# Message passing on a graph: the gathered rows are added on VectorE instead of on TensorE

## The chip, the cores and the metric

The kernel runs on one core of a Trainium2 chip. The metric is the device time of one execution in microseconds (us). Five engines run their own instruction streams and meet through semaphores: TensorE (PE in the profile; its weight loads are PEld), VectorE (DVE), ScalarE (ACT), GpSimd (POOL) and SyncE (SP).

## The reference

A graph has 6250 nodes with 256 features each and 100000 edges, sorted by their destination; every edge has 64 features of its own. All is fp32. Three rounds follow one another, and each takes, for every node, the maximum over its incoming edges:

```python
# round 0
theta_x = (x[dst] - x[src]) @ theta_w.T + theta_b
e = relu(theta_x + x[src] @ phi_w.T + phi_b)
x = layernorm(x + segment_max(e, dst))        # 0 where a node has no edge

# rounds 1 and 2
hv = x @ W_in + b_in
for W, b in ((W_u0, b_u0), (W_u1, b_u1)):
    m = relu(concatenate([hv[src], edge_attr], axis=-1) @ W + b)
    hv = where(has_in, segment_max(m, dst) + hv, hv)

return layernorm(x + relu(hv @ W_ro + b_ro))
```

## The kernel before

**Tables of nodes.** Ahead of each round the kernel multiplies all nodes' features by that round's node weights and writes the products to a table in HBM, 6250 rows of 256 fp32 (1 KB). A message is then a row of the table, gathered by the edge's source; in rounds 1 and 2 the product of the edge's 64 features with the lower part of `W` (`w_e`) is added to it. The bias, the relu and the node's own part are applied after the maximum.

**Steps and pairs.** The edges lie on 128 partitions. Each partition has a run of 782 consecutive edges (`STEPS`), so step t of a round handles 128 edges, one on each partition. Two steps make a pair, and a round has 391 pairs (`GROUPS`; `GS` is 2). One fp32 pair is 128 x 512, which is one PSUM bank.

**Four engines pass the pairs on.** In the steady part of a round:

- GpSimd, in `gather_edges` (L575 to L592), issues one indirect DMA per step (L590), which fetches 128 rows of the table into a slot of `gath`, a ring in SBUF of 38 slots, that is 19 pairs. Before the first step of a pair it waits (L580) until the pair that had that slot 19 pairs earlier has been used: the semaphore is `group_summed`. A landed gather raises `gathered[i]` (`slot_filled(s)`), one semaphore for each of the 19 places.
- TensorE, in `messages` (L856 to L872), writes the edge features' product of the pair to a bank of `edge_ps` (L867, `he_sb` times `w_e`), waits in `wait_rows` for the two gathers of the pair, and adds the gathered rows to the bank with a product by the identity (L869). The last one raises `group_summed`. There are six banks in rounds 1 and 2 and three in round 0 (`EDGE_BANKS`); before TensorE writes to a bank it waits (L862, L840 in round 0) for VectorE's `state_done` of the pair six (three) earlier. In round 0, `first_rows` has the identity product alone (L846), since round 0 has no edge features. Every eight pairs TensorE also makes one tile of the node products (`back`, L762), which ScalarE takes out of PSUM (L660).
- VectorE, in `edge_maxima` (L399 to L423), waits for `group_summed` and for each of the two steps takes `hist[s] = max(hist[s-1] + lift, edges)` with `edges` in PSUM (L415), where `lift` is 0 inside a node's run and a very low number where a new node begins. `hist` is a ring of 24 steps in SBUF. The second one of a pair raises `state_done`. In round 0 VectorE also works out where the runs end (`pick_rows`, `find_ends`).
- SyncE stores `hist` to HBM (`runs`) in chunks of eight steps (L529).

**Ends of rounds.** Then runs that go over from one partition to the next are joined, `gather_maxima` (L605 to L619) fetches each node's last row by 49 indirect DMAs (L617), and VectorE and ScalarE make the new node features, the layernorm among them (L450: two operands in SBUF; L473: one in PSUM and one in SBUF). After that the next round's table is made. The orders of all engines are written out by hand; each queue runs its instructions in that order.

Of the kernel before, what the change touches and what calls it, by code (L numbers as in the profile page):

```python
# [5 lines left out]
P = 128  # L6
NODES, EDGES, D, ED = 6250, 100000, 256, 64
# [6 lines left out]
GS = 2  # L14
GROUPS = STEPS // GS

G, H = 38, 24
# [6 lines left out]
NHE = 4  # L24
# [13 lines left out]
SPILL, SPILL_TILE = 12, 32  # L38
# [10 lines left out]
def gnn_kernel(nc, a):  # L49
# [10 lines left out]
    flat = lambda t: t.rearrange("p k f -> p (k f)")  # L60

    ctx = ExitStack()
    with ctx:
        def sb(name, shape, dt=f32):
            return ctx.enter_context(nc.sbuf_tensor(name, shape, dt))

        def sem(name):
            return ctx.enter_context(nc.semaphore(name))
# [5 lines left out]
        he_sb = sb("he_sb", [P, NHE, HC // 2 * P])  # L74
# [16 lines left out]
        w_e = [sb(f"w_e{r}", [P, 2 * D]) for r in range(2)]  # L91
# [4 lines left out]
        ident = sb("ident", [P, P])  # L96
# [59 lines left out]
        edge_bank = lambda r, t: edge_ps[:, t // 2 % EDGE_BANKS[r], :]  # L156
# [22 lines left out]
        group_summed = sem("group_summed")  # L179
        state_done = sem("state_done")  # L180
# [36 lines left out]
        def groups_to(s):  # L217
            return s // STRIDE * GROUPS + min(s % STRIDE // GS + 1, GROUPS)

        def real(t):  # L220
            return t < STEPS

        def in_spill(s):
            return G <= s < RAW

        def ring_place(s):
            return s if s < G else s - SPILL

        def pairs_in_slot(s):
            at = ring_place(s) // 2  # L230
            steps = [2 * q if 2 * q < G else 2 * q + SPILL for q in range(at % (G // 2), at + 1, G // 2)]
            return sum(real(step % STRIDE) for step in steps)

        def slot_filled(s):
            return gathered[ring_place(s) % G // 2]

        def edge_rows(s):
            if in_spill(s):
                return spill[:, s - G:s - G + 2, :]
            at = ring_place(s) % G  # L240
            return gath[:, at:at + 2, :]
# [5 lines left out]
        def all_written(sems, n):  # L247
            return [(sems[b], 16 * uses(n, b)) for b in range(UNIT_BUFS)]
# [42 lines left out]
        def _(dve):  # L291
            V = nc.vector
# [106 lines left out]
            def edge_maxima(r):  # L399
                for t in range(STEPS):  # L400
                    s = r * STRIDE + t
                    if s == 0:
                        for written, n in all_written(staged_written, 1):
                            dve.wait_ge(written, n)
                    if r == 0 and t == WEIGHTS_AT:
                        weights_and_biases()
                    if r == 0 and t % BODY == 0:
                        pick_rows(col_no[:, :])
                    if s % SC == 0 and s >= H:
                        dve.wait_ge(stored[s // SC % NS], 16 * stores(s // SC - NS))  # L410
                    if s % GS == 0:
                        dve.wait_ge(group_summed, groups_to(s))
                    V.drain()  # L413
                    edges = edge_bank(r, t)[:, t % 2 * D:(t % 2 + 1) * D]
                    state = V.scalar_tensor_tensor(hist[:, s % H, :], hist[:, (s - 1) % H, :], lift[:, t:t + 1], edges,  # L415
                                                   ALU.add, ALU.max)
                    if s % GS == GS - 1:
                        state.then_inc(state_done, 1)
                    if r == 0 and t % BODY == BODY // 2 - 1:
                        i = t // BODY  # L420
                        find_ends(i + 1, node_no[:, 0:1], end_row[:, i:i + 1], float(P))
                        if i == EARLY_TURNS:
                            bias_columns()  # L423
# [141 lines left out]
        def _(pool):  # L565
# [9 lines left out]
            def gather_edges(r):  # L575
                for t in range(STEPS):
                    s = r * STRIDE + t
                    if s % GS == 0 and s >= RAW:
                        before = ring_place(s) - G
                        pool.wait_ge(group_summed, groups_to(before if before < G else before + SPILL))  # L580
                    if s == RAW:
                        pool.wait_ge(edges_loaded, 16 * len(edge_loads))
                        for written, n in all_written(staged_written, 1):
                            pool.wait_ge(written, n)
                    if in_spill(s):
                        pool.indirect_dma_start(spill[:, s - G, :], None, a["x"],
                                                bass.IndirectOffsetOnAxis(src_sb[:, t:t + 1], 0)
                                                ).then_inc(spilled[(s - G) // 2], 16)
                    else:
                        pool.indirect_dma_start(gath[:, ring_place(s) % G, :], None, a["x"] if s < RAW else tables[r],  # L590
                                                bass.IndirectOffsetOnAxis(src_sb[:, t:t + 1], 0)
                                                ).then_inc(slot_filled(s), 16)  # L592
# [163 lines left out]
        def _(pe):  # L756
            T = nc.tensor
# [72 lines left out]
            def wait_rows(s):  # L830
                pe.wait_ge(slot_filled(s), 2 * 16 * pairs_in_slot(s))
# [24 lines left out]
            def messages(r):  # L856
                for g in range(GROUPS):
                    c = (r - 1) * HE_CHUNKS + g * GS // HC
                    if g * GS % HC == 0:
                        pe.wait_ge(he_loaded[c % NHE], 16 * (c // NHE + 1))  # L860
                    if g * GS >= 2 * EDGE_BANKS[r]:
                        pe.wait_ge(state_done, r * GROUPS + g - 2 * EDGE_BANKS[r] // GS + 1)  # L862
                    for t in range(g * GS, (g + 1) * GS, 2):
                        s = r * STRIDE + t
                        bank = edge_bank(r, t)
                        at = s % HC // 2 * P
                        T.matmul(bank, he_sb[:, c % NHE, at:at + P], w_e[r - 1][:, :], start=True, stop=False)  # L867
                        wait_rows(s)
                        last = T.matmul(bank, ident[:, :], flat(edge_rows(s)), start=False, stop=True)  # L869
                    last.then_inc(group_summed, 1)  # L870
                    if g % (BODY // GS) == BODY // GS // 4:
                        back(r * TILES + g // (BODY // GS))  # L872
# [19 lines left out]
            for r in range(ROUNDS):  # L892
# [9 lines left out]
                at = (r * STRIDE + STEPS - 1) % H  # L902
                for h in range(KH):
                    last = T.transpose(join_ps[0][:, h * P:(h + 1) * P], hist[:, at, h * P:(h + 1) * P], ident[:, :])
                last.then_inc(fix_turned, 1)
                pe.wait_ge(fix_scanned, KH * (r + 1))
                for h in range(KH):
                    last = T.transpose(join_ps[1][:, h * P:(h + 1) * P], fix_T[:, h, :], ident[:, :])
# [51 lines left out]
```

## Time and profile before

| | us |
|---|---|
| three runs | 3832.66, 3833.77, 3840.45 |
| median | 3833.77 |
| the profiled execution, its own time | 3835.5 |
| span of the profiled execution | 3833.7 |
| stretch of round 0's edges in it | 109 to 1220 |
| stretch of round 1's edges | 1332 to 2472 |
| stretch of round 2's edges | 2569 to 3718 |

The profile is one execution, recorded by the hardware profiler. Its page gives busy times, waits and chains; the trace behind it can be asked for single instructions, for waits by engine and for stretches. TensorE is busy for 2668.0 us of the span (70%), GpSimd for 2380.7 us (62%), VectorE for 1456.0 us (38%) and ScalarE for 200.3 us (5%). The mean granted TensorE clock is 0.826 of full speed. In the answers, "A <- B" names what ended A's wait. "remote" stands where the profile found no event of an engine or DMA just before the end of the wait ("another core or an unknown queue" on the page), and "issue" where the engine waited for nothing that the profile shows.

### The profile page before, as it was taken

The numbers are of one execution on the slowest core, as the hardware profiler recorded it, in microseconds if no ns is written. First come the engines' busy times: TensorE is split into PE (matmuls) and PEld (weight loads), VectorE is DVE, ScalarE is ACT, GpSimd is POOL, SyncE is SP. The second block draws the span as 40 slices with busy tenths as digits, with TensorE's granted clock in tenths as the row PEclk, the third lists the DMA queues.
The fourth block names the chain that finished last, engine by engine and source line by source line (L and its number), as shares of the span: only waits on it lengthen the run. The fifth ranks groups of instructions, "written<-read, shape, count | busy, mean of one in ns | idle before, by whom it ended". The sixth has DMA issues, their size and how long they took to land.

```text
span 3833.7 us, 24361 instructions
## 1 busy us (share of the span) xinstructions
PE 2668.0 (70%) x6466; PEld 1268.6 (33%) x6466; DVE 1456.0 (38%) x3424; ACT 200.3 (5%) x447; POOL 2380.7 (62%) x2508
## 2 busy tenths in 40 slices
PE   4865555556565757776777777675777787887866
PEld 3632222222222523332333333352333333333334
DVE  0454444444455513333333333322333333332336
ACT  1100000000000500000000000010000000000004
POOL 5456666666664466666666666456666666666644
PEclk7977777777777878898888889887998988888888
DMA  5545555555554646666656666565666665666643
GB/s 199 181 151 185 191 201 196 199 189 191 182 184 155 205 151 223 206 222 206 223 196 215 210 227 215 180 224 165 215 221 216 229 224 199 221 223 208 235 164 124
DMA packets 261239, 762.06 MB, mean 199 GB/s; under 512 B 54675, under 2 KB 107774, under 8 KB 224622
## 3 DMA queue, kind: packets, MB, share of 16 engines
q0 software_dynamic: 120048, 327.78, 28.5%
q1 hardware_dynamic: 87678, 353.79, 23.2%
q10 hardware_dynamic: 53376, 78.93, 6.7%
q8 instruction: 54, 0.88, 0.1%
q14 instruction: 83, 0.68, 0.1%
HBM read 413.88 MB, written 346.40 MB: 198 GB/s over the span
## 4 chain that ended last, share of the span: by engine, by line
PE 46%; another core or an unknown queue 26%; DVE 14%; issue 9%; DVEq 2%; ACT 1%; DMA 1%; POOL 1%; ACTq 0%; SPq 0%; POOLq 0%
PE edge_ps L869 16%; PE edge_ps L867 15%; DVE hist L415 11%; PE edge_ps L846 6%; PE edge_ps L762 4%; PE side_ps L762 2%; PE edge_ps L770 1%; DVEq L413 1%; DVE junk L346 1%; DVEq L345 1%; ACT x_sb L702 0%; DVE hist L450 0%; PE side_ps L880 0%; PE edge_ps L880 0%
## 5 line engine op out<-in xcount | busy, mean ns | idle before, releaser
L590 POOL DMA_INDIRECT gath<-table,src_sb x2296 | 2179.7, 949 | 1216.9 <-issue 619.3
L415 DVE SCALAR_TENSOR_TENSOR hist<-hist,lift,edge_ps 128x256 f32<-128x256 f32 x2346 | 1126.5, 480 | 2077.3 <-remote 1060.8
L867 PE MATMUL edge_ps<-w_e,he_sb 128*128 128x512 f32 x1564 | 932.7, 681 | 531.0 <-DVE hist L415 366.3
L869 PE MATMUL edge_ps<-gath,ident 128*128 128x512 f32 x1564 | 894.6, 654 | 28.8 <-issue 15.9
L846 PE MATMUL edge_ps<-gath,ident 128*128 128x512 f32 x732 | 499.6, 810 | 375.0 <-DVE hist L415 303.9
L867 PEld LDWEIGHTS edge_ps<-w_e,he_sb 128*128 128x128 f32 x1564 | 310.1, 213 | 998.0 <-issue 638.1
L869 PEld LDWEIGHTS edge_ps<-gath,ident 128*128 128x128 f32 x1564 | 331.5, 213 | 467.3 <-issue 447.7
L846 PEld LDWEIGHTS edge_ps<-gath,ident 128*128 128x128 f32 x732 | 163.5, 247 | 644.2 <-DVE hist L415 437.5
L660 ACT COPY hv_sb<-side_ps 128x256 f32<-128x256 f32 x147 | 54.8, 373 | 3265.0 <-remote 2574.1
L617 POOL DMA_INDIRECT gath<-runs,end_row x147 | 144.9, 986 | 76.8 <-issue 41.7
L770 PE MATMUL edge_ps<-dst_f,onehot 128*128 128x512 f32 x200 | 89.7, 577 | 30.3 <-DVE onehot L338 18.4
L762 PE MATMUL edge_ps<-x_sb,hv_sb 128*128 128x256 f32 x196 | 50.6, 425 | 53.8 <-issue 28.7
L770 PEld LDWEIGHTS edge_ps<-dst_f,onehot 128*128 128x128 f32 x200 | 42.1, 222 | 100.6 <-issue 70.3
L762 PE MATMUL edge_ps<-w_ro,hist 128*128 128x256 f32 x196 | 53.1, 417 | 27.4 <-ACT hist L689 14.7
L599 POOL DMA_INDIRECT fix_rows<-runs,fix_from x3 | 2.8, 946 | 100.1 <-DMA runs<-hist 100.1
L762 PE MATMUL edge_ps<-w_n,hist 128*128 128x256 f32 x196 | 53.5, 423 | 15.8 <-ACT hist L689 10.9
L762 PEld LDWEIGHTS edge_ps<-x_sb,hv_sb 128*128 128x128 f32 x196 | 41.8, 216 | 62.1 <-issue 29.8
L762 PE MATMUL edge_ps<-x_sb,back_T 128*128 128x256 f32 x200 | 51.0, 401 | 7.0 <-ACT back_T L715 5.7
L762 PE MATMUL edge_ps<-w_in_n,hist 128*128 128x256 f32 x196 | 52.7, 400 | 0.0
L346 DVE TENSOR_SCALAR_CACHE_REDUCE junk<-edge_ps,node_no 128x782 f32<-128x782 f32 x49 | 50.6, 1032 | 4.5
L762 PE MATMUL side_ps<-w_theta,hv_sb 128*128 128x256 f32 x196 | 51.2, 386 | 0.0
L762 PEld LDWEIGHTS edge_ps<-w_ro,hist 128*128 128x128 f32 x196 | 38.2, 205 | 37.5 <-ACT hist L689 18.7
(136 smaller groups left out, 1154.9 us busy)
## 6 DMA issues: line engine op xcount, KB each, us to landing
runs<-hist SPq DMA_DIRECT2D x285, 1024.0 KB
he_sb<-in_he ACTq DMA_DIRECT2D x194, 256.0 KB
gath<-table,src_sb POOLq DMA_INDIRECT x2296
table<-hist SPq DMA_DIRECT2D x72, 256.0 KB
back_T<-x1T ACTq DMA_DIRECT2D x98, 128.0 KB
runs<-hist SPq DMA_DIRECT2D x33, 256.0 KB
x_sb<-in_x SPq DMA_DIRECT2D x49, 128.0 KB
back_T<-msgT ACTq DMA_DIRECT2D x49, 128.0 KB
```

Source lines behind the costliest of these rows:

```text
L345: V.drain()
L346: V.tensor_scalar(junk[:, :], query_ps[:, 0:STEPS], nodes, 0.0, ALU.is_lt, ALU.add, accum_out=counts[:, 1:2])
L413: V.drain()
L415: state = V.scalar_tensor_tensor(hist[:, s % H, :], hist[:, (s - 1) % H, :], lift[:, t:t + 1], edges, ALU.add, ALU.max)
L590: pool.indirect_dma_start(gath[:, ring_place(s) % G, :], None, a["x"] if s < RAW else tables[r], bass.IndirectOffsetOnAxis(src_sb[:, t:t + ...
L617: pool.indirect_dma_start(rows(u)[:, k, :], None, runs[0:SPARE, :], bass.IndirectOffsetOnAxis(end_row[:, lo + k:lo + k + 1], 0)).then_inc( ...
L660: A.copy(hv_sb[:, n % TILES, :], back_ps(n)).then_inc(back_kept, 1)
L762: last = T.matmul(to, left, right, start=(m == 0), stop=(bias is None and m == len(terms) - 1))
L770: last = T.matmul(query_ps[:, lo:hi], onehot[:, :], dst_f[:, lo:hi], start=True, stop=True)
L846: last = T.matmul(edge_bank(0, t), ident[:, :], flat(edge_rows(t)), start=True, stop=True)
L867: T.matmul(bank, he_sb[:, c % NHE, at:at + P], w_e[r - 1][:, :], start=True, stop=False)
L869: last = T.matmul(bank, ident[:, :], flat(edge_rows(s)), start=False, stop=True)
```

## The change

TensorE makes only the edge features' product in rounds 1 and 2, raises `group_summed` on it, and does not wait for the gathers there. VectorE waits for the gathers and for the product, adds the bank to the two gathered rows in place in `gath` (128 x 512, one operand in PSUM and one in SBUF; L416 in the new file), and takes the two maxima from there (L422), with both `hist` and `gath` in SBUF. In round 0 the maxima still read PSUM. GpSimd waits for VectorE's `state_done` instead of TensorE's `group_summed` before it refills a slot; this holds for all three rounds, round 0 too. Gathers stand on L597 of the new file, TensorE's product on L874. Rings, banks, stores and the rest are as they were.

```diff
@@ -408,10 +408,17 @@
                         pick_rows(col_no[:, :])
                     if s % SC == 0 and s >= H:
                         dve.wait_ge(stored[s // SC % NS], 16 * stores(s // SC - NS))
-                    if s % GS == 0:
+                    if t % 2 == 0 and r > 0:
+                        dve.wait_ge(slot_filled(s), 2 * 16 * pairs_in_slot(s))
+                    if t % 2 == 0:
                         dve.wait_ge(group_summed, groups_to(s))
+                    if t % 2 == 0 and r > 0:
+                        V.tensor_tensor(flat(edge_rows(s)), edge_bank(r, t), flat(edge_rows(s)), ALU.add)
                     V.drain()
-                    edges = edge_bank(r, t)[:, t % 2 * D:(t % 2 + 1) * D]
+                    if r == 0:
+                        edges = edge_bank(r, t)[:, t % 2 * D:(t % 2 + 1) * D]
+                    else:
+                        edges = edge_rows(s - t % 2)[:, t % 2, :]
                     state = V.scalar_tensor_tensor(hist[:, s % H, :], hist[:, (s - 1) % H, :], lift[:, t:t + 1], edges,
                                                    ALU.add, ALU.max)
                     if s % GS == GS - 1:
@@ -577,7 +584,7 @@
                     s = r * STRIDE + t
                     if s % GS == 0 and s >= RAW:
                         before = ring_place(s) - G
-                        pool.wait_ge(group_summed, groups_to(before if before < G else before + SPILL))
+                        pool.wait_ge(state_done, groups_to(before if before < G else before + SPILL))
                     if s == RAW:
                         pool.wait_ge(edges_loaded, 16 * len(edge_loads))
                         for written, n in all_written(staged_written, 1):
@@ -864,9 +871,7 @@
                         s = r * STRIDE + t
                         bank = edge_bank(r, t)
                         at = s % HC // 2 * P
-                        T.matmul(bank, he_sb[:, c % NHE, at:at + P], w_e[r - 1][:, :], start=True, stop=False)
-                        wait_rows(s)
-                        last = T.matmul(bank, ident[:, :], flat(edge_rows(s)), start=False, stop=True)
+                        last = T.matmul(bank, he_sb[:, c % NHE, at:at + P], w_e[r - 1][:, :], start=True, stop=True)
                     last.then_inc(group_summed, 1)
                     if g % (BODY // GS) == BODY // GS // 4:
                         back(r * TILES + g // (BODY // GS))
```

## Rows read from the trace of the kernel before

**Rows 1.** The profile's page, part 4: the chain that ended last, by engine
```profile
PE 46%; another core or an unknown queue 26%; DVE 14%; issue 9%; DVEq 2%; ACT 1%; DMA 1%; POOL 1%; ACTq 0%; SPq 0%; POOLq 0%
```

**Rows 2.** Busy time by stage, round 1's edges: PE, PEld, DVE, ACT, POOL, clock, DMA, GB/s
```profile
1332.00:2472.00 1140.00, 843.46 (x1811) 361.44 (x1811) 375.71 (x783) 18.25 (x49) 741.31 (x782) 0.86 0.61 208
```

**Rows 3.** Timeline, 20 to 60 us, products ahead of round 0
```profile
19.69 4.91 PE L762 MATMUL edge_ps<-x_sb,hv_sb 128*128 128x256 f32 x22
...
34.65 0.59 ACT L641 COPY hist<-edge_ps 128x512 f32<-128x512 f32 x1 [15.60 <-issue]
...
35.29 3.78 PE L762 MATMUL edge_ps<-x_sb,hv_sb 128*128 128x256 f32 x8 [10.69 <-issue]
...
55.98 0.95 POOL L586 DMA_INDIRECT x_sb<-in_x,src_sb  x1 [0.30 <-issue]
56.35 0.59 ACT L641 COPY hist<-edge_ps 128x512 f32<-128x512 f32 x1 [21.11 <-remote]
```

**Rows 4.** Waits, round 1's edges (1332 to 2472): total us, times, longest us
```profile
POOL gath L590 <- remote: 103.4, 41, 5.6
POOL gath L590 <- PE edge_ps L869: 59.3, 55, 3.8
...
DVE hist L415 <- remote: 330.6, 54, 13.0
...
PE edge_ps L867 <- DVE hist L415: 186.4, 47, 9.8
...
PE edge_ps L869 <- DMA gath<-table,src_sb: 4.6, 2, 2.5
```

**Rows 5.** Timeline, the end of round 1's gathers, 2443 to 2472 us
```profile
2444.47 0.94 POOL L590 DMA_INDIRECT gath<-table,src_sb  x1 [0.30 <-issue]
...
2448.86 14.58 DVE L415 SCALAR_TENSOR_TENSOR hist<-hist,lift,edge_ps 128x256 f32<-128x256 f32 x26 [3.21 <-PE edge_ps L869]
...
2468.53 1.03 DVE L415 SCALAR_TENSOR_TENSOR hist<-hist,lift,edge_ps 128x256 f32<-128x256 f32 x2 [0.62 <-PE edge_ps L869]
```

**Rows 6.** Timeline, a stop of the gathers in round 1, 2027 to 2037 us
```profile
2029.14 1.02 PE L869 MATMUL edge_ps<-gath,ident 128*128 128x512 f32 x2
...
2034.08 3.29 DVE L415 SCALAR_TENSOR_TENSOR hist<-hist,lift,edge_ps 128x256 f32<-128x256 f32 x6 [6.03 <-remote]
2034.25 0.95 POOL L590 DMA_INDIRECT gath<-table,src_sb  x1 [2.43 <-remote]
...
2035.17 2.08 PE L867 MATMUL edge_ps<-w_e,he_sb 128*128 128x512 f32 x2 [5.01 <-DVE hist L415]
```

**Rows 7.** The page, part 5: maxima and identity products, groups of one kind
```profile
L415 DVE SCALAR_TENSOR_TENSOR hist<-hist,lift,edge_ps 128x256 f32<-128x256 f32 x2346 | 1126.5, 480 | 2077.3 <-remote 1060.8
...
L869 PE MATMUL edge_ps<-gath,ident 128*128 128x512 f32 x1564 | 894.6, 654 | 28.8 <-issue 15.9
```

**Rows 8.** GpSimd's waits, round 2's edges (2569 to 3718)
```profile
POOL gath L590 <- remote: 116.7, 55, 5.0
POOL gath L590 <- PE edge_ps L869: 45.7, 37, 4.5
```

**Rows 9.** Groups of instructions between rounds 1 and 2, 2472 to 2569 us
```profile
L617 POOL DMA_INDIRECT gath<-runs,end_row x49 | 46.4, 948 | 24.5 <-issue 13.4 <-remote 9.4 <-DMA runs<-fix_rows,fix_to 1.7
...
L473 DVE TENSOR_TENSOR hist<-edge_ps,hv_sb 128x512 f32<-128x512 f32 x24 | 16.5, 692 | 72.2 <-issue 29.0 <-remote 26.7 <-PE edge_ps L762 16.3
```

**Rows 10.** Groups of instructions after round 2, 3718 to 3834 us
```profile
L617 POOL DMA_INDIRECT gath<-runs,end_row x49 | 49.4, 1009 | 24.2 <-issue 13.4 <-remote 5.3 <-PE side_ps L880 2.5
...
L450 DVE SCALAR_TENSOR_TENSOR hist<-hist,x_sb 128x512 f32<-128x512 f32 x24 | 16.7, 694 | 2.2 <-issue 0.4
...
L450 DVE SCALAR_TENSOR_TENSOR hist<-hist,x_sb 128x256 f32<-128x256 f32 x1 | 0.4, 424 | 0.1
```

**Rows 11.** GpSimd's waits, round 0's edges (109 to 1220)
```profile
POOL gath L590 <- remote: 106.4, 55, 3.7
POOL gath L590 <- PE edge_ps L846: 71.7, 46, 15.5
```

## The prediction, made before the changed kernel was timed

> **What bounds the kernel now.** I read the chain of waits first, then busy time by stage, the waits of each engine in one stage, and last the timeline where gathers stop. The chain puts 46% of the span on TensorE and 26% on "another core or an unknown queue" [rows 1]; since one core runs, that second name needs an explanation. By stage no engine is full. In round 1's edges, a stretch of 1140 us, TensorE is busy 843 us, GpSimd 741 and VectorE 376 [rows 2].
>
> GpSimd's 741 us are misleading. A gather lasts 0.95 us and the next one starts 0.30 us later even when nothing holds it up [rows 3], so 782 gathers take 782 x 1.25 = 978 us. Beyond that GpSimd waits 103.4 us in 41 remote stops and 59.3 us in 55 that TensorE's L869 ends [rows 4]. Less the 0.30 us of each of these 96, 133.9 us are lost: 978 + 134 = 1112 us, and about 28 us follow the last gather, which is issued at 2444.5 [rows 5]. **The train of gathers paces a round; what can change is its duration per gather, its stops, and the tail.**
>
> What are the stops? At 2029.14 TensorE's last L869 begins, and it is over by 2030.2; VectorE has waited for it since 2028.05 and resumes at 2034.08, after 6.03 us. GpSimd, which wants an older pair of the same semaphore, stops for 2.43 us and goes on at 2034.25. TensorE, whose banks are all full, follows VectorE at 2035.17, idle for 5.01 us [rows 6]. So TensorE's work had been finished, but its semaphore showed some 4 us late. The same is seen ahead of round 0, where no gathered row is involved: TensorE ends L762's products at 24.6, ScalarE takes the first at 34.65 and the next at 56.35, after 15.60 and 21.11 us without work, while GpSimd issues gather upon gather [rows 3]. As soon as the train has ended, at 2448.86, VectorE makes 26 maxima without a break, and from then on it follows TensorE by under a microsecond [rows 5]. In round 1 VectorE spends 330.6 us in remote waits, and TensorE 186.4 us waiting for VectorE's maxima [rows 4]. My reading: while GpSimd issues gathers, an increment by TensorE reaches the engines that wait for it late. TensorE's busy share in the chain is then no bound.
>
> **The change part by part.** *The identity products go.* 1564 instructions, 894.6 us busy [rows 7]. TensorE waits for free banks 186 us in round 1 alone [rows 4], so this time lies beside the train of gathers. I take 0. The upper bound of a gain is all the stops of rounds 1 and 2: 133.9 us, and for round 2 (116.7 + 45.7) - 92 x 0.30 = 134.8 us [rows 8], together 269 us.
>
> *VectorE's work grows.* The nearest row to the new add is L473, PSUM plus SBUF at 128 x 512: 692 ns [rows 9]. The nearest to the new maximum is L450 at 128 x 256 with both operands in SBUF: 424 ns [rows 10], against 480 ns for the old one [rows 7]. Between maxima that follow each other lie 14.58/26 - 0.480 = 0.081 us [rows 5]. A pair costs 0.692 + 2 x 0.425 + 3 x 0.081 = 1.79 us, and 391 pairs 700 us a round. That is under the 978 us of the train, which covers it: 0, as long as the train is the slower one.
>
> *Slots come free later in rounds 1 and 2.* GpSimd waited for TensorE's late semaphore; now VectorE waits for the same late semaphore, works a pair, and only then releases the slot. What is queued behind GpSimd's wait is the whole train. The 96 remote stops of the two rounds (41 and 55) [rows 4, 8] are those where TensorE's work was not the limit. At full price they give 96 x 1.79 = 172 us. I take two thirds, 115 us, since a stop that lengthens moves the later demands back as well, and some of the next stop is then already paid; the share is a choice, and the bounds are 0 and all 188 stops, 337 us.
>
> *VectorE's wait for the gathers* is new, with the maxima queued behind it and GpSimd behind these. TensorE waited for the same landings 4.6 us in round 1 [rows 4]. I take 0; the bound is about 10 us in two rounds.
>
> *Slots come free later in round 0 too*, since the wait was changed for all rounds. There is no add there: a release is two maxima later, 2 x (0.480 + 0.081) = 1.12 us. The 55 remote stops [rows 11] give 62 us, which I take. Bounds: 0, and all 101 stops, 113 us.
>
> *The maxima have both operands in SBUF.* In the two phases where the node rows are fetched, L617 lasts 948 ns on average beside L473, which reads PSUM, and 1009 ns beside 25 instructions of L450, which read SBUF twice [rows 9, 10]. 49 x 0.061 = 3.0 us over these 25 is 0.12 us for each. A maximum is shorter, 0.425 against 0.694 us; it meets a gather less often and holds it for less, so I scale by the square: 0.12 x 0.375 = 0.045 us, and 1564 of them make 70 us on the train. Bounds: 0, and 0.12 us each, 188 us. The add has one operand in PSUM, as L473 has, beside which the gathers stayed short; I take 0.
>
> A rule speaks against the change here. The Trainium skill, "SBUF — State Buffer", section "Who interferes with whom", says that a VectorE instruction with two SBUF inputs contends with a GpSimd instruction that reads SBUF, and that whoever issues second on the shared ports blocks for the whole instruction. The trace agrees that there is a hold-up, but at 0.12 us for 0.69 us of VectorE; by the full block the sum would be some 4690 us.
>
> *The tail.* After the last gather, 13 pairs of maxima that took 14.58 us [rows 5] take 13 x 1.79 = 23.3 us: 8.7 us in each of two rounds, 17 us. Bounds: 0 and 20 us.
>
> Sum: 0 + 0 + 115 + 0 + 62 + 70 + 17 = 264 us on the profiled execution's 3835.5 us: 4099.5. The median of the runs shown is 1.7 us lower: **4098 us**, 7% slower. A measurement of this kernel can tell about 0.2%, 8 us, from no change.
>
> **The rivals.** *TensorE's own work makes its increments late* (faster). If they come late because its queue of matmuls is full, half the matmuls would bring them early, and the stops vanish: 3835.5 - 269 + 70 - 2 = 3635 us; if half of the stops go, about 3770. For it: the chain's 46% [rows 1], and 55 stops that L869 ended [rows 4]. Against it: the lateness at 34.65, when TensorE had been idle for 10 us [rows 3]. It decides if VectorE's remote waits fall far below 330 us a round. Chance 0.16.
>
> *The later release is hidden* (no change). VectorE releases in bursts; if its burst is over before the landed gathers let GpSimd go on anyway, and the two SBUF reads cost nothing in such bursts, the time stays near 3834 us. For it: at 2034.08 and 2034.25 VectorE and GpSimd resume together, as if one event let both go [rows 6]. Against it: a release that depends on VectorE can't come in that same moment. Chance 0.09.
>
> *Every maximum blocks the gathers for its whole length* (much slower). 1564 x 0.425 = 665 us in place of the 70: about 4690 us. Against it: 25 instructions of 0.694 us would have added 17.4 us to the 49 gathers beside them, and 3.0 were seen [rows 10]. (It is what the rule of the Trainium skill's page "SBUF — State Buffer", named above, would make of this kernel.) Chance 0.05.
>
> **How the numbers follow.** My forecast has 0.70. Its lower bounds lead back to no change; its upper ones, 337 + 10 + 113 + 188 + 20 = 668 us, to about 4500 if all held at once. Of the 0.70, 0.04 lies above 4330, where some two thirds of that would have to hold. The faster rival has a third of its chance between 3770 and no change. So 3770 to 4330 leaves out 0.11 below, and 0.04 and 0.05 above: it holds the time 8 times in 10. Faster by over 0.2%: 0.16. Within: 0.09. Slower: the forecast and the third rival, 0.75.
>
> **What would show each step.** The add near 690 ns and the maximum near 425; GpSimd's stops no longer ended by TensorE but by VectorE, and longer, about 190 us net a round instead of 134, in round 0 up by some 60; the mean gather up from 948 to about 990 ns in rounds 1 and 2 and unchanged in round 0; TensorE's busy time down by some 890 us with no gain from it; VectorE still in remote waits for hundreds of microseconds a round. The forecast is wrong if the stops of rounds 1 and 2 shrink (TensorE's work was the cause), if gathers of rounds 1 and 2 stay at 948 ns (no hold-up), or if round 0 keeps its 1111 us.

## The result and the profile after

The changed kernel took 3894.83 us (median of 8 runs, 3884.32 to 3903.30), the kernel before 3837.03 us (10 runs) on the same chip: ratio 1.0151, 95% interval 1.0138 to 1.0164. It is slower by 58 us. The forecast was slower by 264 us; the range, 3770 to 4330 us, held the time by its width, and the size was off by a factor of more than four.

Chips differ: the kernel before took 3801 to 3826 us on those of the experiments. So every experiment is compared by its ratio to the kernel before in its own job, and a ratio of one job with a ratio of another only where they lie well apart.

The page of the changed kernel, parts 4 and 5 (chain that ended last; groups: busy us, mean ns of one, idle before):

```profile
another core or an unknown queue 28%; DVE 21%; PE 20%; DVEq 14%; issue 12%; DMA 1%; ACT 1%; POOL 1%; ACTq 0%; SPq 0%; POOLq 0%
...
L597 POOL DMA_INDIRECT gath<-table,src_sb x2296 | 2203.9, 960 | 1256.9 <-issue 703.8
L874 PE MATMUL edge_ps<-w_e,he_sb 128*128 128x512 f32 x1564 | 1021.1, 760 | 1130.1 <-DVE hist L422 696.1
L416 DVE TENSOR_TENSOR gath<-edge_ps,gath 128x512 f32<-128x512 f32 x782 | 536.4, 686 | 960.9 <-remote 745.2
L422 DVE SCALAR_TENSOR_TENSOR hist<-hist,lift,gath 128x256 f32<-128x256 f32 x1564 | 758.7, 485 | 125.6 <-issue 10.7
...
L422 DVE SCALAR_TENSOR_TENSOR hist<-hist,lift,edge_ps 128x256 f32<-128x256 f32 x782 | 375.6, 480 | 554.6 <-remote 313.3
```

TensorE's share of the chain falls from 46% [rows 1] to 20%, and its identity products of rounds 1 and 2 are gone [rows 7]. The add takes 686 ns, as forecast; the maximum takes 485 ns and not 424, so two SBUF operands made it no shorter than the one in PSUM (480). The gather's mean over all rounds is 960 ns.

Busy time in the edges of rounds 1 and 2 (columns as in [rows 2]):

```profile
1357.00:2507.00 1150.00, 604.94 (x1027) 205.63 (x1027) 626.04 (x1172) 18.23 (x49) 753.42 (x782) 0.72 0.62 206
...
2606.00:3780.00 1174.00, 574.11 (x1219) 230.87 (x1219) 621.54 (x1173) 18.23 (x49) 757.23 (x782) 0.74 0.61 206
```

In round 1 TensorE is busy for 605 us instead of 843 and VectorE for 626 instead of 376 [rows 2], in a stretch that is 10 us longer. The granted TensorE clock, a mean between its levels of 1.2 and 2.4 GHz, falls from 0.86 to 0.72 in this stretch. Over the whole execution TensorE is busy for 2134.1 us instead of 2668.0: 534 us less, and not the some 890 that the prediction named as a sign. One reason is the product that is left, which takes 760 ns on average where it took 681 (L867 of the kernel before). Waits (total us, times, longest): GpSimd in round 0, GpSimd and VectorE in round 1, GpSimd, VectorE and TensorE in round 2.

```profile
POOL gath L597 <- DVE hist L422: 228.9, 90, 44.7
...
POOL gath L597 <- DVE hist L422: 103.8, 60, 12.9
...
DVE gath L416 <- remote: 329.3, 79, 16.4
...
DVE gath L416 <- DMA gath<-table,src_sb: 18.0, 3, 14.5
...
POOL gath L597 <- DVE hist L422: 173.1, 63, 7.2
...
DVE gath L416 <- remote: 415.9, 35, 27.6
...
PE edge_ps L874 <- DVE hist L422: 445.0, 94, 27.3
```

GpSimd's stops are now ended by VectorE. VectorE's remote waits are as long as before (329 us in round 1, [rows 4]: 331; 416 and 398 in round 2), although TensorE's work is halved and no longer waits for gathers. The new wait for the gathers themselves took 18.0 us in three times in round 1, and 10.4 us in five in round 2. One stop of round 2 in the timeline:

```profile
3283.96 1.10 PE L874 MATMUL edge_ps<-w_e,he_sb 128*128 128x512 f32 x2 [0.69 <-issue]
...
3297.72 0.94 POOL L597 DMA_INDIRECT gath<-table,src_sb  x1 [0.30 <-issue]
...
3303.56 0.69 DVE L416 TENSOR_TENSOR gath<-edge_ps,gath 128x512 f32<-128x512 f32 x1 [19.75 <-remote]
...
3305.64 0.94 POOL L597 DMA_INDIRECT gath<-table,src_sb  x1 [6.98 <-DVE hist L422]
```

TensorE makes the last of six products at 3284 and stops, since its banks are full. VectorE, idle for 19.75 us, takes up the oldest of these six, made at 3277, only at 3303.56, nearly 5 us after the last gather's end (3298.66). The trace also records the events of `group_summed` themselves: none is recorded between 3281.02 and 3303.47, then six within 0.21 us. One pair of VectorE later, 2.08 us, GpSimd goes on. In the kernel before these two started 0.17 us apart [rows 6].

Where the 61.5 us between the two profiled executions lie, from the first and last gather of each round's train in the timelines (the stops are the idle time between gathers beyond 0.305 us each, summed):

| stretch, us | before | after | difference |
|---|---|---|---|
| up to round 0's train | 109.1 | 111.9 | +2.8 |
| train of round 0 (stops in it) | 1077.2 (158.2) | 1097.8 (183.0) | +20.6 (+24.8) |
| last gather of round 0 to first of round 1 | 145.9 | 147.4 | +1.5 |
| train of round 1 (stops) | 1112.3 (133.9) | 1119.4 (129.1) | +7.1 (-4.8) |
| to round 2 | 124.6 | 129.3 | +4.7 |
| train of round 2 (stops) | 1115.1 (136.6) | 1148.6 (154.3) | +33.5 (+17.7) |
| last gather to the end | 149.5 | 140.8 | -8.7 |

In rounds 1 and 2 a gather lasted 963.4 and 968.6 ns on average instead of 948.0: 782 x 0.0154 + 782 x 0.0206 = 28 us. The stops of these rounds, priced at +115 us, grew by 13.

### The profile page after: what moved, and what is told of

It reads as the page before. It is cut to its first block, busy times and chain, and to the rows that moved or that the text cites. A ratio compares the mean times of both kernels' runs of the same rounds, so it can differ in the third digit from the quotient of the medians.

```text
span 3895.2 us, 22601 instructions
## 1 busy us (share of the span) xinstructions
PE 2134.1 (55%) x4902; PEld 948.4 (24%) x4902; DVE 1953.8 (50%) x4206; ACT 199.9 (5%) x447; POOL 2404.8 (62%) x2508
## 3 DMA queue, kind: packets, MB, share of 16 engines
q1 hardware_dynamic: 87678, 353.79, 23.7%
## 4 chain that ended last, share of the span: by engine, by line
another core or an unknown queue 28%; DVE 21%; PE 20%; DVEq 14%; issue 12%; DMA 1%; ACT 1%; POOL 1%; ACTq 0%; SPq 0%; POOLq 0%
DVE hist L422 16%; DVEq L417 13%; PE edge_ps L853 7%; PE edge_ps L874 5%; PE edge_ps L769 4%; DVE gath L416 3%; PE edge_ps L777 2%; PE side_ps L769 1%; POOL gath L597 1%; DVE junk L346 1%; DVEq L345 1%; ACT x_sb L709 0%; PE edge_ps L885 0%; PE side_ps L885 0%
## 5 line engine op out<-in xcount | busy, mean ns | idle before, releaser
L597 POOL DMA_INDIRECT gath<-table,src_sb x2296 | 2203.9, 960 | 1256.9 <-issue 703.8
L874 PE MATMUL edge_ps<-w_e,he_sb 128*128 128x512 f32 x1564 | 1021.1, 760 | 1130.1 <-DVE hist L422 696.1
L416 DVE TENSOR_TENSOR gath<-edge_ps,gath 128x512 f32<-128x512 f32 x782 | 536.4, 686 | 960.9 <-remote 745.2
L422 DVE SCALAR_TENSOR_TENSOR hist<-hist,lift,gath 128x256 f32<-128x256 f32 x1564 | 758.7, 485 | 125.6 <-issue 10.7
L874 PEld LDWEIGHTS edge_ps<-w_e,he_sb 128*128 128x128 f32 x1564 | 284.4, 222 | 1774.8 <-issue 897.8
L853 PE MATMUL edge_ps<-gath,ident 128*128 128x512 f32 x732 | 495.0, 801 | 359.1 <-DVE hist L422 261.0
L422 DVE SCALAR_TENSOR_TENSOR hist<-hist,lift,edge_ps 128x256 f32<-128x256 f32 x782 | 375.6, 480 | 554.6 <-remote 313.3
L853 PEld LDWEIGHTS edge_ps<-gath,ident 128*128 128x128 f32 x732 | 158.6, 242 | 619.9 <-DVE hist L422 380.9
L769 PE MATMUL side_ps<-w_in_n,back_T 128*128 128x256 f32 x196 | 71.7, 505 | 0.0
L769 PEld LDWEIGHTS side_ps<-w_in_n,back_T 128*128 128x128 f32 x196 | 53.3, 272 | 46.0 <-issue 40.0
L769 PE MATMUL side_ps<-w_in_ro,back_T 128*128 128x256 f32 x196 | 63.1, 454 | 0.3 <-issue 0.3
L769 PEld LDWEIGHTS side_ps<-w_in_ro,back_T 128*128 128x128 f32 x196 | 47.9, 245 | 41.5 <-issue 35.8
```

What stands on the lines that cost most here:

```text
L416: V.tensor_tensor(flat(edge_rows(s)), edge_bank(r, t), flat(edge_rows(s)), ALU.add)
L769: last = T.matmul(to, left, right, start=(m == 0), stop=(bias is None and m == len(terms) - 1))
L853: last = T.matmul(edge_bank(0, t), ident[:, :], flat(edge_rows(t)), start=True, stop=True)
L874: last = T.matmul(bank, he_sb[:, c % NHE, at:at + P], w_e[r - 1][:, :], start=True, stop=True)
```

## The experiments

All ratios in one table; trains and stops are worked out from each profile as above.

| kernel | ratio to before, 95% interval | trains 1, 2 | gather ns 1, 2 | stops 1, 2 |
|---|---|---|---|---|
| before_again | 0.9995, 0.9983 to 1.0008 | 1105.7, 1108.0 | 948, 948 | 127, 130 |
| after_again | 1.0158, 1.0132 to 1.0184 | 1122.9, 1121.2 | 968, 966 | 129, 129 |
| r0_back | 1.0102, 1.0086 to 1.0118 | 1122.0, 1129.3 | 967, 967 | 129, 137 |
| late_release | 1.0043, 1.0029 to 1.0057 | 1113.2, 1119.1 | 945, 945 | 137, 143 |
| psum_add | 1.0195, 1.0171 to 1.0220 | 1115.0, 1144.7 | 945, 945 | 139, 169 |
| max_psum | 1.0202, 1.0181 to 1.0223 | 1109.8, 1144.7 | 945, 945 | 134, 169 |
| two_adds | 1.0222, 1.0195 to 1.0250 | 1114.6, 1131.7 | 973, 974 | 117, 133 |
| early_release | 1.0065, 1.0047 to 1.0083 | 1110.8, 1118.9 | 948, 948 | 132, 140 |
| light_pe | 0.9942, 0.9925 to 0.9958 | 1101.8, 1104.3 | 946, 946 | 125, 128 |
| drain12 | 1.0123, 1.0104 to 1.0141 | 1118.8, 1138.5 | 948, 948 | 140, 160 |
| drain8 | 1.0100, 1.0079 to 1.0121 | 1132.2, 1137.4 | 945, 945 | 156, 161 |
| ring30 | 0.9918, 0.9902 to 0.9935 | 1105.1, 1106.2 | 945, 945 | 129, 130 |
| ring24 | 0.9896, 0.9877 to 0.9915 | 1112.4, 1113.2 | 945, 945 | 136, 137 |
| after_ring24 | 1.0079, 1.0060 to 1.0097 | 1117.3, 1140.7 | 966, 967 | 125, 148 |
| banks5 | 1.0018, 1.0005 to 1.0031 | 1111.5, 1116.9 | 945, 945 | 136, 141 |
| half_gathers | 0.7983, 0.7969 to 0.7998 | 701, 739 | 945, 945 | none of this kind |
| half_incs | 1.0010, 0.9997 to 1.0024 | 1106.0, 1109.2 | 945, 945 | 130, 133 |

The controls were the two kernels themselves:

> The changed kernel itself, as a control on the chip of the next three. Both theories: 1.5% over the kernel before, about +58 us, with few long stops of GpSimd (some 25 in a round, each 32 gathers apart) wherever it settles into its period.

> The kernel before itself, for a profile of it on the chip of the next three. Both theories: ratio 1.00; trains of about 1065, 1105 and 1110 us on a chip whose kernel before takes 3800 us, with GpSimd starting 0.17 us after VectorE at the end of a long stop.

Both came out so. But the changed kernel's round 2 had here no fixed period: 1121.2 us, against 1148.6 in its first profile, where 22 stops of some 6.6 us lay exactly 32 gathers apart. Such a period is in the second round's train of psum_add and max_psum as well (7.1 us every 32 gathers, 1144.7 us).

### What the later release costs

Round 0 alone undone:

```diff
-                        pool.wait_ge(state_done, groups_to(before if before < G else before + SPILL))
+                        pool.wait_ge(group_summed if r == 0 else state_done,
+                                     groups_to(before if before < G else before + SPILL))
```

> The changed kernel, with GpSimd in round 0 again waiting for TensorE's group_summed, as before. Theory (the train of round 0 got 21 us longer, 1077.2 to 1097.8 us, because slots come free two maxima later): round 0's train back to about 1077 us, the whole about 3874 us. Rival (the 21 us are scatter between executions, or come from another part of the change): the whole stays at 3885 to 3900 us.

Its round 0 took 1064.7 us, as the kernel before on such a chip (1067.0), while after_again took 1095.0. The ratio falls from 1.0151 and 1.0158 to 1.0102: some 20 us of the 58 are round 0's, as in the table above. The rival falls.

The release alone, on the kernel before:

```diff
-                        pool.wait_ge(group_summed, groups_to(before if before < G else before + SPILL))
+                        pool.wait_ge(group_summed if r == 0 else state_done,
+                                     groups_to(before if before < G else before + SPILL))
```

> The kernel before, with one edit: in rounds 1 and 2 GpSimd waits for VectorE's state_done instead of TensorE's group_summed; products and maxima as before. Theory (a stop that lasts longer lets more of TensorE's late increments out, and so shortens the stops behind it): 0 to +15 us on the kernel before. Rival (each remote stop is longer by the work of a pair, two maxima of 0.56 us here, two thirds of 96 stops, as the prediction had it): +72 us; the changed kernel then hid as much again by a gain from TensorE's lighter work.

+0.43%, 16 us: just above the theory's 0 to 15, far from +72. In its long stops GpSimd started 1.30 us after VectorE (median of 25 and 23 stops of over 3 us), and still the stops' sum was 137 and 143 us.

The add made twice:

```diff
+                        V.tensor_tensor(junk[:, 0:2 * D], edge_bank(r, t), flat(edge_rows(s)), ALU.add)
                         V.tensor_tensor(flat(edge_rows(s)), edge_bank(r, t), flat(edge_rows(s)), ALU.add)
```

> The changed kernel with the add made twice (once into a scratch tile), so that each slot comes free 0.77 us later. The prediction's price of a later release, 115 us for 1.79 us, gives +49 us on the changed kernel. Theory (a longer stop lets more pairs through, so stops become fewer): 0 to +20 us, about 25 stops a round, each longer by up to 0.8 us or further apart.

1.0222 against 1.0158 on the same chip, +24 us, a little over the theory and half of the old price. None of it is in the stops, 117 and 133 us. Between the profiles of two_adds and after_again, 23.7 us apart, 27.7 us lie behind the three rounds' last gathers (6.5, 13.6 and 7.6), where VectorE has to finish what lies in the ring. Not all of that is the second add's: round 0 has none, and what a train leaves behind it differs between executions. Behind the last gather 28, 29 and 38 maxima were left in after_again, and 38, 35 and 37 in two_adds. In round 2, with 38 and 37, the time from the last gather to the last maximum went from 34.7 to 42.8 us.

### Whether the two SBUF operands cost time

```diff
-                        V.tensor_tensor(flat(edge_rows(s)), edge_bank(r, t), flat(edge_rows(s)), ALU.add)
+                        V.tensor_tensor(edge_bank(r, t), edge_bank(r, t), flat(edge_rows(s)), ALU.add)
...
-                        edges = edge_rows(s - t % 2)[:, t % 2, :]
+                        edges = edge_bank(r, t)[:, t % 2 * D:(t % 2 + 1) * D]
```

> The changed kernel, but VectorE writes the sum back to PSUM, and the maxima read it there, so that no instruction of VectorE has two operands in SBUF. Theory (two SBUF operands hold up gathers): L597's mean in rounds 1 and 2 back from 963 and 969 to 948 ns, the maximum at 480 ns, and the whole 25 to 30 us shorter than the changed kernel, about 3867 us. Rival (the gathers are held up by something else, as VectorE's higher load): the gathers stay at 963 to 969 ns and the time within 8 us of the changed kernel.

Half of each was wrong: the gathers came back to 945 ns, the time did not fall. max_psum has the second half of this edit alone; the maxima then leave out the gathered rows.

> The changed kernel, add included, but the maxima of rounds 1 and 2 read the product in PSUM instead of the sum in SBUF, so that the gathered rows are left out of the maxima; every instruction and wait stays but this operand. Theory (the two SBUF operands lengthen the gathers, and the gathers pace the round): gathers from 963 and 969 back to 945 to 948 ns, and some 28 us less than the changed kernel. Rival (what the gathers gain comes back as longer stops, as the kernel that adds in PSUM suggests): gathers back, the time within 10 us of the changed kernel.

The groups of max_psum over the whole span, and GpSimd's waits in its round 2:

```profile
L594 POOL DMA_INDIRECT gath<-table,src_sb x2296 | 2171.7, 946 | 1267.0 <-issue 682.0 <-DVE hist L419 537.8 <-DMA table<-hist 47.2
...
L416 DVE TENSOR_TENSOR gath<-edge_ps,gath 128x512 f32<-128x512 f32 x782 | 535.5, 685 | 952.0 <-remote 795.7 <-issue 79.1 <-PE edge_ps L871 43.0
...
L419 DVE SCALAR_TENSOR_TENSOR hist<-hist,lift,edge_ps 128x256 f32<-128x256 f32 x2346 | 1126.1, 480 | 687.6 <-remote 300.0 <-PE edge_ps L850 115.2 <-issue 96.8
```

```profile
POOL gath L594 <- DVE hist L419: 186.5, 59, 9.1
```

The rival held: no gain, 1.0202 against 1.0158. What 1564 gathers got shorter (0.0225 and 0.0204 us each, 33 us) the stops took back: 134 + 169 = 303 us against 129 + 129 = 258. So the operands do lengthen the gathers, and that lengthening is not on the path as a sum: without it the whole got no shorter.

The same place with the slots freed by the add, and round 0 as before:

```diff
-                        V.tensor_tensor(edge_bank(r, t), edge_bank(r, t), flat(edge_rows(s)), ALU.add)
+                        V.tensor_tensor(edge_bank(r, t), edge_bank(r, t), flat(edge_rows(s)), ALU.add).then_inc(rows_added, 1)
...
-                        pool.wait_ge(state_done, groups_to(before if before < G else before + SPILL))
+                        held = before if before < G else before + SPILL
+                        if held < STRIDE:
+                            pool.wait_ge(group_summed, groups_to(held))
+                        else:
+                            pool.wait_ge(rows_added, groups_to(held) - GROUPS)
```

> The kernel that adds in PSUM, with the slots freed by the add itself instead of by the second maximum, 1.04 us of maxima earlier, and with round 0 as before. Theory (the release comes at the end of each stop, so a stop is shorter by about 1 us): 25 us or more below the changed kernel with round 0 as before, that is 0 to +20 us on the kernel before. Rival (the stops' length is set by the late increments alone): no gain on the +43 us of the changed kernel with round 0 as before.

1.0065 against r0_back's 1.0102, about 14 us less, and 25 us over the kernel before: the direction is the theory's, the size about half. But r0_back adds in `gath`, and this kernel in PSUM. Against psum_add, with round 0's some 20 us taken off (1.0195 - 0.0053 = 1.0142, an estimate), it is about 29 us less. A long stop of it in the timeline:

```profile
3004.48 0.94 POOL L599 DMA_INDIRECT gath<-table,src_sb  x1 [0.30 <-issue]
...
3010.74 0.70 DVE L417 TENSOR_TENSOR edge_ps<-edge_ps,gath 128x512 f32<-128x512 f32 x1 [11.56 <-remote]
...
3011.71 0.94 POOL L599 DMA_INDIRECT gath<-table,src_sb  x1 [6.29 <-DVE edge_ps L417]
```

GpSimd starts 0.97 us behind VectorE; its long stops of round 2 last 6.0 us instead of psum_add's 7.1, again every 32 gathers.

### What makes the increments late, and what sets the stops

TensorE's work without the edge features' product (left out of the result):

```diff
-                        T.matmul(bank, he_sb[:, c % NHE, at:at + P], w_e[r - 1][:, :], start=True, stop=False)
...
-                        last = T.matmul(bank, ident[:, :], flat(edge_rows(s)), start=False, stop=True)
+                        last = T.matmul(bank, ident[:, :], flat(edge_rows(s)), start=True, stop=True)
```

> The kernel before without the edge features' product L867 in rounds 1 and 2 (left out of the result): TensorE makes the identity product alone, with the waits for gathers and banks as they were. Theory (TensorE's work is off the path; its increments are late whatever it does): within 10 us of the kernel before. Rival (lighter work of TensorE shortens the stops, and in the changed kernel that gain pays for the later release): 100 us or more shorter than before.

-0.58%, 22 us: neither. Against before_again the trains are 3.9 and 3.7 us shorter, and 7.4 and 6.3 us went behind the last gathers of rounds 1 and 2, where VectorE follows TensorE closely [rows 5]. TensorE is no bound of the trains, but it counts in the tails.

Every second gather of rounds 1 and 2 left out (odd steps use old rows; TensorE's waits count one gather a pair):

```diff
-                    else:
+                    elif r == 0 or t % 2 == 0:
                         pool.indirect_dma_start(gath[:, ring_place(s) % G, :], None, a["x"] if s < RAW else tables[r],
```

> The kernel before with every second gather of rounds 1 and 2 left out (odd steps then use old rows): 391 gathers a round, 489 us if nothing held them up. Theory (TensorE's increments are late only because gathers are issued back to back): they come through, and TensorE's two products, 1.72 us a pair at full clock, set a round of 680 to 760 us. Rival (they are late by some 12 us whatever GpSimd does): six pairs in 15 us and more, a round of about 1000 us.

Round 1's train took from 1326.5 to 2027.5, 701 us. Its busy times, and VectorE's waits in it:

```profile
1326.00:2066.00 740.00, 725.96 (x1813) 337.54 (x1813) 376.01 (x784) 18.25 (x49) 369.79 (x392) 0.99 0.73 252
```

```profile
DVE hist L415 <- PE edge_ps L871: 321.0, 367, 16.1
DVE hist L415 <- remote: 9.7, 2, 8.0
```

TensorE is busy for 726 of 740 us at a clock of 0.99, and VectorE waits for it by name; its remote waits are 9.7 us instead of 331. Round 2's train took 739 us. The theory holds: the increments are late because of the dense gathers.

The trace's events of the semaphores say the same (some are missing from the record). In round 1's train of the kernel before, 151 of 324 events of `group_summed` came over 1.5 us after the last end of a TensorE product that raises it, and 88 came within 0.1 us of the event before; in half_gathers it is 6 and 4 of 361. VectorE's events of `state_done` came within 0.02 us of its maximum in both kernels, all 167 and 258. So what is late is TensorE's update itself, and not the engine that waits for it. A rival falls with the same lines: the DMA engines' mean load is not the cause, since half_gathers moved 252 GB/s at a busy share of 0.73, and the kernel before 208 at 0.61 [rows 2].

GpSimd made to wait for its own gathers every 12 or 8 pairs (24 or 16 steps):

```diff
+                    if r > 0 and t > 0 and t % 24 == 0:
+                        pool.wait_ge(slot_filled(s - 2), 2 * 16 * pairs_in_slot(s - 2))
```

> The kernel before, with GpSimd in rounds 1 and 2 waiting every 12 pairs until its own last gather has landed, some 1.8 us for each of 32 waits a round. Theory (TensorE's increments come out once the gathers in flight have landed): the stops at the full ring mostly go, and the two rounds get 50 us or more shorter together. Rival (they come out only after a longer silence, 3 us and more behind the last gather): the waits come on top or merge with the stops, 0 to +110 us.

> The same with a wait every 8 pairs, 48 a round. Theory: also shorter than before, the stops at the full ring gone altogether. Rival: 0 to +170 us, worse than with 12 pairs.

The rival held in that both are slower, by 1.2% and 1.0%; that 8 pairs would be worse than 12 did not come out. That a silence up to the landing is too short fits the long stops of before_again, though these two runs do not show it: the last landing came 1.75 us behind the last gather's end, and VectorE went on 3.2 to 3.8 us behind that end (medians of rounds 1 and 2).

A smaller ring:

```diff
-G, H = 38, 24
+G, H = 30, 24
```

> The kernel before with a ring of 15 pairs instead of 19 (30 steps). Theory (between two long stops a round gets as far as the ring reaches, so the ring sets how many stops there are, and a stop's length is set by the late increments): stops at most 24 gathers apart, mostly 16 to 20, of the same 3 to 4.5 us, and 20 to 40 us more in each of the three rounds. Rival (the late increments alone set the number of stops): no change.

GpSimd's waits in round 1's edges of before_again and of ring30, the same job:

```profile
POOL gath L590 <- remote: 93.1, 43, 5.9
POOL gath L590 <- PE edge_ps L869: 59.2, 53, 3.7
```

```profile
POOL gath L590 <- remote: 102.3, 41, 4.7
POOL gath L590 <- PE edge_ps L869: 57.9, 70, 3.0
```

The stops are the same, so the theory fell; and the kernel got 0.8% faster, which neither expected. 35.9 us lie between the two profiles: 11.2 in round 0's train, 2.4 in the other two, and 22.1 behind the last gathers (7.4, 8.8, 5.9), where less is left to finish: 26, 22 and 26 maxima behind the last gather instead of 38, 30 and 32. That the smaller ring also shortened round 0's train was not followed up.

> The kernel before with a ring of 12 pairs instead of 19. Theory (the stops don't depend on the ring, and a smaller ring leaves fewer pairs to finish behind a round's last gather): trains of rounds 1 and 2 unchanged, another 5 us less behind the last gather of each round than with 15 pairs, in all 40 to 60 us less than the kernel before. Rival (at 12 pairs the ring begins to set the stops, since long stops lie 24 gathers apart): trains longer by 20 us and more, the time no shorter than with 15 pairs.

> The changed kernel with a ring of 12 pairs. Theory: as in the kernel before, 40 to 60 us less than the changed kernel, so about the time of the kernel before, and still 1.5% over the one before with this ring. Rival (a later release asks for the deeper ring): no gain, or a loss.

The ring of 12 pairs (`G, H = 24, 24`) gives 0.9896: faster than both kernels of this study, by 1.0% than the one before, 40 us, the theory's lower end. The changed kernel gains 0.8% by it, some 30 us and not 40 to 60, and stays 1.0079/0.9896 = 1.8% over the other.

Fewer banks (`edge_ps` keeps its size):

```diff
-EDGE_BANKS = (3, 6, 6)
+EDGE_BANKS = (3, 5, 5)
```

> The kernel before with five PSUM banks instead of six in rounds 1 and 2. Theory (what TensorE has in its banks comes through at a stop, so the banks set how far a round gets between two long stops): stops 20 instead of 24 gathers apart, and rounds 1 and 2 some 25 us longer each, +50 us. Rival (the banks don't matter, the gathers alone set the pace): within 10 us of the kernel before.

+0.18%, 7 us: the rival. From TensorE's product to VectorE's start (pairs before which VectorE was idle, medians of rounds 1 and 2) it took 12.7 and 13.1 us in before_again and 10.0 and 9.5 with five banks: the lateness is no fixed delay.

Half as many increments by TensorE, each by two, in rounds 1 and 2:

```diff
-                    last.then_inc(group_summed, 1)
+                    if g % 2 == 1:
+                        last.then_inc(group_summed, 2)
+                    elif g == GROUPS - 1:
+                        last.then_inc(group_summed, 1)
```

> The kernel before, with TensorE in rounds 1 and 2 raising group_summed once for two pairs, by two, instead of once a pair; products, maxima and rings as before. In every run so far GpSimd's stops of rounds 1 and 2 come to 117 to 169 us a round, in most to 125 to 140, whatever the release, the ring or the banks, which is about 0.33 us for each of 391 increments. Theory (TensorE's increments pass only while GpSimd is silent, and each costs its share of silence): stops of 65 to 100 us a round, and 60 to 130 us less in all. Rival (the stops hang on the gathers, not on the number of increments): stops as before, 0 to +20 us, since half of the increments come a pair later.

No change, stops of 130 and 133 us, and VectorE's remote waits went up instead (round 1, against 331 us in [rows 4] and 348 in before_again):

```profile
DVE hist L415 <- remote: 484.5, 51, 19.8
```

The sum of the stops does not hang on the number of increments either.

## Why the prediction was right and wrong

**Right:** slower, and these parts of the mechanism. The train of gathers paces a round; TensorE's increments come late under dense gathers (half_gathers); GpSimd's long stops end one pair of VectorE later, 2.08 us where 0.17 were, so 1.91 us for the forecast 1.79; light work of TensorE gave almost nothing in the trains. That the range held the time is no merit of the sum. The range began below no change, and the four terms that had a price were all too large.

**Wrong: the term of the later release in rounds 1 and 2.** The step was "At full price they give 96 x 1.79 = 172 us. I take two thirds, 115 us". It multiplied the price of one stop by the number of stops before, as if that number were fixed. Measured: +13 us between the two profiles, and 16 us for the later release alone (late_release). Stops that lie within four gathers of each other, counted as one, went from 38 and 41 (3.5 and 3.3 us each) to 28 and 23 (4.6 and 6.7 us). The stops got longer and fewer, and the next came later: on average 28 and 34 gathers on, where it had been 21 and 19 (782 gathers by their number). That a longer stop lets more pairs through fits this, with six increments together in the stop above, but no run shows it by itself. The step itself had named this payback and kept it to a third. In these two profiles it was nearly whole, and in late_release 16 us were left of 96 x 1.13 = 108. early_release got back 14 to 29 us for a release some 1.1 us earlier.

**Wrong: the other sizes, all in the same direction.** Round 0 was priced at 62 us and cost 20 (r0_back), for the same reason: its stops too were multiplied, and they went from 47 of 3.4 us to 35 of 5.2. The two SBUF operands were priced at 70 us; the gathers got 28 us longer in sum, 28/1564 = 0.018 us a maximum where 0.045 had been scaled from L450. The Trainium skill's rule ("SBUF — State Buffer", section "Who interferes with whom": the second on the shared ports blocks for the whole instruction) would make that up to 0.485 us each, an estimate from the maximum's length here; the trace shows the contention, not the whole block. And even these 28 us are not to be added: max_psum took them away and gained nothing. The tail was priced at 17 us; between and behind the rounds the two profiles differ by only +1.5 + 4.7 - 8.7 = -2.5 us. The step took the 13 pairs that VectorE made in one go for the whole tail. Behind these VectorE had followed TensorE [rows 5], whose lighter work the sum had at 0. From the last gather to the last maximum it was 26.8 and 33.7 us before, with 36 and 38 maxima left, and 31.3 and 24.9 us after, with 36 and 28. So a tail of 36 grew by 4.5 us, and round 2's got shorter because its train happened to end with less left. light_pe shows that TensorE set the pace there before: round 1's tail took 21.0 us for 37 maxima, and 26.7 for 30 in before_again.

**Wrong: a bound.** VectorE's wait for the gathers was priced at 0 with a bound of about 10 us. It came to 18.0 + 10.4 = 28.4 us; what of that reached the trains, no run shows.

**The rivals.** TensorE's work was not the bound; the late increments outlived its halving. That the release is hidden entirely was wrong for round 0 and nearly right for rounds 1 and 2. Whole blocking did not occur.

**What stays open.** Of the 58 us some 20 are round 0's (r0_back), and the later release alone costs some 16 in the other two (late_release). No run splits the last 20 or so: there the release is later by the add as well, and the gathers are longer. What holds TensorE's increments back is not shown, only that half the gathers free them. And the stops of rounds 1 and 2 come to 117 to 143 us a round in most runs, 0.15 to 0.18 us a gather, whatever the release, the ring, the banks or the number of increments. No run here says what sets this sum, nor why some second rounds settle into a period of 32 gathers, with 140 (early_release) to 169 us.

## What to carry to other kernels

A stall that recurs is not a fixed count times a price: here the stops got longer and fewer, and a delay at their end was largely paid back. Forecast the sum from a whole period, stop and free run together. Contention that lengthens the pacing instruction need not show in the time where the same queue also stops for slots: here taking it away gained nothing. And a ring that is deeper than the stops need only leaves more to finish when the stage ends: here 12 pairs beat 19 by 1.0%.

## What was not expected of the hardware

TensorE's semaphore increments arrived 12 to 13 us (median) after the product while GpSimd issued a gather every 1.25 us, and 0.11 us after it where every second gather was left out (VectorE's start, before_again and half_gathers). In long stops they came together, and VectorE went on 0.8 to 3.4 us after the last gather had landed (medians by round, the kernel before, before_again and the changed kernel). VectorE's own increments came within 0.02 us in all recorded events of round 1's train. The time from product to arrival went down to 10 us with five banks instead of six. A VectorE maximum of 128x256 took 485 ns with both operands in SBUF and 480 with one in PSUM.
